# Gathering embedding rows set by set, with the grams spread over the layers, later w3 and w4 loads, and bias rows spread by TensorE

**Profiler page.** How to read it: one execution, slowest core, us unless ns; L and a number is a source line. 1 busy time by engine, 2 the same in 40 slices (tenths; PEclk the granted TensorE clock), 3 DMA queues, 4 the chain that set the end, 5 groups by cost and what they waited for, 6 DMA issues and landing times.

```text
span 195.7 us, 3866 instructions
## 1 busy us (share of the span) xinstructions
PE 161.7 (83%) x1745; PEld 124.3 (64%) x1745; DVE 64.3 (33%) x91; ACT 49.1 (25%) x79; POOL 105.0 (54%) x111
## 2 busy tenths in 40 slices
PE   2999995126149999996999998799899779999983
PEld 1334431014139988874898886699788568988852
DVE  3032704423144542320536140352613133422211
ACT  3355679104025212011231110133111013111110
POOL 3787877878777787777777777777400000000000
PEclk9999999755555999999699999999999999999999
DMA  3998878699734333244443334343300000000000
GB/s 93 323 265 253 268 217 249 169 259 304 231 53 57 53 48 55 53 54 54 55 57 57 54 50 56 55 55 54 48 0 0 3 3 3 0 0 0 0 3 0
DMA packets 8323, 17.68 MB, mean 90 GB/s; under 512 B 2677, under 2 KB 3961, under 8 KB 8178
## 3 DMA queue, kind: packets, MB, share of 16 engines
q0 software_dynamic: 3328, 6.82, 22.4%
q1 hardware_dynamic: 4978, 10.60, 16.8%
HBM read 17.41 MB, written 0.00 MB: 89 GB/s over the span
## 4 chain that ended last, share of the span: by engine, by line
PE 67%; POOL 14%; issue 10%; DMA 4%; DVE 2%; ACT 1%; DVEq 0%
PE mp L401 23%; POOL rows L281 14%; PE tp L368 12%; PE mp L424 11%; PE gp L344 7%; PE gp L333 5%; PE mp L436 4%; DMA rows<-in_emb,row_of 3%; PE tp L381 2%; PE gp L357 1%; DMA idx<-in_cat_idx 1%; DVE xb L622 1%; DVE zt L616 1%; PE gp L381 0%; DVE z L655 0%
## 5 line engine op out<-in xcount | busy, mean ns | idle before, releaser
L281 POOL DMA_INDIRECT rows<-in_emb,row_of x104 | 104.2, 1001 | 33.9 <-issue 30.8
L333 PE MATMUL gp<-ident,rows 128*128 128x128 f32 x104 | 17.7, 295 | 11.5 <-DMA rows<-in_emb,row_of 11.4
L368 PE MATMUL tp<-xt,w 117*128 117x128 f32 x192 | 26.5, 292 | 0.7 <-ACT xt L509 0.7
L401 PE MATMUL mp<-w2h,a1h 128*128 128x512 f32 x64 | 26.0, 407 | 0.7 <-DVE z L655 0.7
L368 PEld LDWEIGHTS tp<-xt,w 117*128 117x128 f32 x192 | 25.0, 206 | 1.5 <-issue 0.9
L401 PE MATMUL mp<-w2l,a1h 128*128 128x512 f32 x64 | 25.6, 400 | 0.0
L401 PE MATMUL mp<-w2h,a1l 128*128 128x512 f32 x64 | 25.4, 398 | 0.0
L333 PEld LDWEIGHTS gp<-ident,rows 128*128 128x128 f32 x104 | 13.8, 153 | 15.9 <-DMA rows<-in_emb,row_of 13.2
L344 PE MATMUL gp<-zt 128*32 128x27 f32 x1024 | 13.6, 205 | 11.7 <-issue 10.8
L344 PEld LDWEIGHTS gp<-zt 128*32 128x32 f32 x1024 | 11.9, 120 | 14.6 <-issue 13.7
L616 DVE COPY zt<-gp 128x512 f32<-128x512 f32 x12 | 12.6, 1047 | 17.7 <-PE gp L333 17.7
(11 more groups left out here) (64 smaller groups left out, 158.9 us busy)
## 6 DMA issues: line engine op xcount, KB each, us to landing
w<-in_wt SPq DMA_DIRECT2D x13, 512.0 KB, 4.8
rows<-in_emb,row_of POOLq DMA_INDIRECT x104, 3.4
w<-in_wt SPq DMA_DIRECT2D x3, 468.0 KB
bc<-in_rows SPq DMA_DIRECT2D x1, 1024.0 KB, 11.2
wd_sb<-in_wd SPq DMA_DIRECT2D x1, 512.0 KB, 3.2
w1d<-in_wt SPq DMA_DIRECT2D x1, 512.0 KB, 5.5
wdf_sb<-in_wdf SPq DMA_DIRECT2D x1, 128.0 KB, 3.2
idx<-in_cat_idx SPq DMA_DIRECT2D x1, 52.0 KB, 2.1
```

Source lines behind the costliest of these rows:

```text
L281: pool.indirect_dma_start(out=rows[:, n % RING, :], out_offset=None, in_=emb.rearrange("c v e -> (c v) e"), in_offset=bass.IndirectOffsetO ...
L333: last = pe.transpose(gp[:, 2 + g % 2, n * P:(n + 1) * P], rows[:, (N_CAT * t + f0 + n) % RING, :], ident[:])
L368: last = pe.matmul(tp[:, m // 4, (m % 4) * P:(m % 4 + 1) * P], w1[0:PC, k, m * P:(m + 1) * P], xt[0:PC, k, :], start=(k == 0), stop=(k == ...
L401: last = pe.matmul(mp[:, h, :], a[:, k, :], w[:, k, cols], start=(k == 0 and part == 0), stop=(k == M1 - 1 and part == 2))
```

**Starting point.**

| What | us |
|---|---|
| median of three runs | 197.6 |
| the profiled execution's own time | 197.5 |
| its span | 195.7 |
| TensorE matmuls, busy | 161.7 (83% of the span) |
| TensorE weight loads, busy (beside the matmuls) | 124.3 |
| GpSimd, busy | 105.0 |
| VectorE (DVE), busy | 64.3 |
| ScalarE (ACT), busy | 49.1 |

**Computes.**

```python
fm = emb_table[jnp.arange(N_CAT)[None, :], cat_idx]
h = jax.nn.relu(dense_x @ Wd1 + bd1)            # 13 -> 512
h = jax.nn.relu(h @ Wd2 + bd2)                  # 512 -> 256
dense = jax.nn.relu(h @ Wdf + bdf)              # 256 -> 128
Z = jnp.concatenate([fm, dense[:, None, :]], axis=1)    # 27 vectors of 128
S = jnp.einsum('bie,bje->bij', Z, Z)            # the grams
iu, ju = np.triu_indices(N_CAT + 1, k=1)
interactions = S[:, iu, ju]                     # 351 pairs
x = jnp.concatenate([interactions, dense], axis=-1)
x = jax.nn.relu(x @ Wt1 + bt1)                  # 479 -> 1024
x = jax.nn.relu(x @ Wt2 + bt2)                  # 1024 -> 1024
x = jax.nn.relu(x @ Wt3 + bt3)                  # 1024 -> 512
x = jax.nn.relu(x @ Wt4 + bt4)                  # 512 -> 256
return jax.nn.sigmoid(x @ Wo + bo)
```

**Patch.**

- The rows are gathered in another order. The tile's 128 samples are taken as four sets of 32. One gather of 128 rows now brings four categories for 32 samples; six such blocks and half of a shared one make a set (the shared one has the last two categories of two sets). The number of gathers stays at 104. The indices are laid out for this in memory, and the row offsets are built on DVE and GpSimd.
- The transposes come in eight groups of four, three, four and two blocks. The grams of a set (a quarter of the tile's) are put behind its groups, under layers 1, 2 and 3 of the tile before (`GRAMS_1` to `GRAMS_3`).
- The layer 3 turn and layer 4 of tile 0 go under layer 1 of tile 1, as they did for the later tiles.
- The w3 loads wait for the last gather of tile 0 and then for one another; w4 waits for the last of them. The w1 loads also go one after another.
- The bias rows come as one row of 8 KB, which TensorE spreads over the partitions with four matmuls against a row of ones; DVE copies the result.

```diff
-ZG = 4
-Z_GROUPS = [(f, min(ZG, N_CAT - f)) for f in range(0, N_CAT, ZG)]
-NG = len(Z_GROUPS)
-ACT_ZT, DVE_ZT = 5, 3
+SETS = 4
+SET = P // SETS
+BF = P // SET
+SET_BLOCKS = 6
+BLOCKS = N_CAT
+SET_COLUMNS = TILES * SETS * SET_BLOCKS
+GROUP_BLOCKS = [4, 3, 4, 2] * 2
+NG = len(GROUP_BLOCKS)
+GROUP_FROM = [sum(GROUP_BLOCKS[:g]) for g in range(NG)]
+ACT_ZT, DVE_ZT = 5, 6
 
 RING = 38
 
 
 
 PRODUCTS_2, PRODUCTS_3 = 6 * M1, 3 * M2
-FEATURES_1 = [{1: [0], 3: [1], 6: [2]}, {0: [0], 1: [1], 4: [2]}, {0: [0], 1: [1], 3: [2], 7: [3]}, {}]
-FEATURES_2 = [{10: [3], 32: [4]}, {4: [3], 20: [4], 40: [5]}, {18: [4], 40: [5]}, {}]
-FEATURES_3 = [{2: [5], 16: [6]}, {2: [6]}, {0: [6]}, {}]
-GRAMS_AT = [PRODUCTS_3, 6, 6, PRODUCTS_3]
-PAIRS_AT = PRODUCTS_3 - 3
-
-
-GROUPS_BEFORE_TURN = 8
+FEATURES_1 = [{1: [0], 4: [1]}, {0: [0], 2: [1]}, {0: [0], 1: [1]}, {}]
+FEATURES_2 = [{0: [2], 8: [3], 22: [4], 36: [5]}, {0: [2], 4: [3], 20: [4], 32: [5]}, {0: [2], 2: [3], 14: [4], 26: [5], 44: [6]}, {}]
+FEATURES_3 = [{2: [6], 10: [7]}, {0: [6], 6: [7]}, {2: [7]}, {}]
+GRAMS_1 = [{7: 0}, {5: 0}, {5: 0}, {}]
+GRAMS_2 = [{14: 1, 42: 2}, {10: 1, 40: 2}, {8: 1, 34: 2}, {}]
+GRAMS_3 = [{16: 3}, {12: 3}, {8: 3}, {}]
+PAIRS_AT = [PRODUCTS_3, PRODUCTS_3, 22, None]
+
+
 TURN_3_AT, LAYER_4_AT = 1, 4
 TURN_2 = PRODUCTS_2 // 2 + 6
...
+
+
+def block_column(t, i):
+
+    u, i = divmod(BLOCKS * t + i, BLOCKS // 2)
+    if i == SET_BLOCKS:
+        return SET_COLUMNS + u
+    return 2 * SET_BLOCKS * u + (i if i < SET_BLOCKS else i - 1)
+
+
+def group_of(i):
+
+    return max(g for g in range(NG) if GROUP_FROM[g] <= i)
 
 
...
+            ones = sb("ones", [1, P], where=start)
+            base = sb("base", [P, TILES * BLOCKS], I32, where=start)
+            step = sb("step", [P, SET_COLUMNS], I32, where=start)
+            quarter = sb("quarter", [P, 1], where=start)
         a1h = sb("a1h", [P, M1, P], F32R)
         a1l = sb("a1l", [P, M1, P], F32R)
...
-            order = "p g q f -> p q g f" if g % 2 == 0 else "p g q f -> p f q g"
-            return zt[:, :, :, f0:f0 + nf].rearrange(order)
-
-        def transposed(g):
-            nf = Z_GROUPS[g][1]
-            order = "p (f q g) -> p q g f" if g % 2 == 0 else "p (f q g) -> p f q g"
-            return gp[:, 2 + g % 2, 0:nf * P].rearrange(order, f=nf, q=Q)
+        def zt_features(j, f0, f1):
+
+            return zt[:].rearrange("p g q f -> p (g q) f")[:, SET * j:SET * (j + 1), f0:f1]
+
+        def transposed(g, n0, nf):
+
+            return gp[:, 2 + g % 2, n0 * SET:(n0 + nf) * SET].rearrange("p (f r) -> p r f", f=nf)
 
         def turned_bank(t, h):
...
-                if c < 2:
-                    sp.wait_ge(w_in[M1 - 2 + c], 16)
+                if c == 0:
+                    sp.wait_ge(w_in[M1 - 1], 16)
                 else:
-                    sp.wait_ge(w1_in[0], 16)
+                    sp.wait_ge(w1_in[c - 1], 16)
                 sp.dma_start(w1[0:PC, c, :], wt1[c * PC:(c + 1) * PC, :]).then_inc(w1_in[c], 16)
+            sp.wait_ge(w1_in[2], 16)
+            sp.dma_start(bias_row[:], rows_in).then_inc(rows_sem, 16)
+            sp.wait_ge(gathered[0][NG - 1], 16 * GROUP_BLOCKS[NG - 1])
             for n in range(M1, SPLIT_LOADS):
-                sp.wait_ge(w1_in[2] if n < M1 + 2 else w_in[n - 2], 16)
+                if n > M1:
+                    sp.wait_ge(w_in[n - 1], 16)
                 load_to_split(n)
+            sp.wait_ge(w_in[SPLIT_LOADS - 1], 16)
             sp.dma_start(w4[:], wt4.rearrange("(k p) n -> p k n", p=P)).then_inc(w4_in, 16)
-            sp.dma_start(bc[:], bass.AP(tensor=rows_in.tensor, offset=rows_in.offset, ap=[[0, P], [1, N_ROWS]])).then_inc(rows_sem, 16)
             sp.wait_ge(probs_ready, 1)
             sp.dma_start(out.rearrange("(t p) c -> t (p c)", p=P), probs[:]).then_inc(out_done, 16)
             sp.wait_ge(out_done, 16)
 
         @block.gpsimd
         def _(pool):
-            pool.iota(base[:], pattern=[[0, TILES], [VOCAB, N_CAT]], base=0, channel_multiplier=0).then_inc(base_made, 1)
+            pool.iota(step[:], pattern=[[0, SETS * TILES], [VOCAB, SET_BLOCKS]], base=0, channel_multiplier=0).then_inc(step_made, 1)
             pool.memset(ident[:], 0.0).then_inc(ident_made, 1)
             pool.wait_ge(ident_made, 1)
             pool.affine_select(out=ident[:], in_=ident[:], compare_op=ALU.not_equal, fill=1.0, base=0,
                                pattern=[[-1, P]], channel_multiplier=1).then_inc(ident_made, 1)
             pool.wait_ge(idx_step, 4)
             for t in range(TILES):
-                for f in range(N_CAT):
-                    n = N_CAT * t + f
...
+                        pool.wait_ge(ft_ready, NG * before + group_of(was) + 1)
+                    c = block_column(t, i)
                     pool.indirect_dma_start(
                         out=rows[:, n % RING, :], out_offset=None, in_=emb.rearrange("c v e -> (c v) e"),
-                        in_offset=bass.IndirectOffsetOnAxis(ap=row_of[:, t, f:f + 1].bitcast(U32), axis=0),
-                    ).then_inc(gathered[t % 2][f // ZG], 16)
+                        in_offset=bass.IndirectOffsetOnAxis(ap=row_of[:, c:c + 1].bitcast(U32), axis=0),
+                    ).then_inc(gathered[t % 2][group_of(i)], 16)
 
         @block.tensor
         def _(pe):
...
 
-                f0, nf = Z_GROUPS[g]
-                pe.wait_ge(gathered[t % 2][g], 16 * nf * (t // 2 + 1))
+                i0, nb = GROUP_FROM[g], GROUP_BLOCKS[g]
+                pe.wait_ge(gathered[t % 2][g], 16 * nb * (t // 2 + 1))
                 if g == 2:
                     pe.wait_ge(zt_act, ACT_ZT * t + 1)
                 elif g == 3:
-                    pe.wait_ge(zt_dve, DVE_ZT * t + 1)
+                    pe.wait_ge(zt_dve, DVE_ZT * t + 2)
                 elif g == 4:
                     pe.wait_ge(zt_act, ACT_ZT * t + 3)
                 elif g == 5:
-                    pe.wait_ge(zt_dve, DVE_ZT * t + 2)
+                    pe.wait_ge(zt_dve, DVE_ZT * t + 3)
                 elif g == 6:
                     pe.wait_ge(zt_act, ACT_ZT * t + 4)
-                for n in range(nf):
-                    last = pe.transpose(gp[:, 2 + g % 2, n * P:(n + 1) * P], rows[:, (N_CAT * t + f0 + n) % RING, :], ident[:])
+                elif g == 7:
+                    pe.wait_ge(zt_dve, DVE_ZT * t + 5)
+                for n in range(nb):
+                    last = pe.transpose(gp[:, 2 + g % 2, n * P:(n + 1) * P], rows[:, (BLOCKS * t + i0 + n) % RING, :], ident[:])
                 last.then_inc(ft_ready, 1)
 
-            def grams(t, g0, g1):
-
-                if g0 == 0:
-                    pe.wait_ge(zt_act, ACT_ZT * (t + 1))
-                    pe.wait_ge(zt_dve, DVE_ZT * (t + 1))
-                for g in range(g0, g1):
+            def grams(t, j):
+
+                pe.wait_ge(zt_act, ACT_ZT * t + (2, 3, 4, 5)[j])
+                pe.wait_ge(zt_dve, DVE_ZT * t + (1, 3, 4, 6)[j])
+                for g in range(GROUPS // SETS * j, GROUPS // SETS * (j + 1)):
                     for q in range(Q):
                         c = SQ * (g % 16)
                         last = pe.matmul(gp[SQ * q:SQ * (q + 1), g // 16, c:c + NZ], zt[:, g, q, :], zt[:, g, q, 0:NZ], start=True, stop=True)
-                if g1 == GROUPS:
+                if j == SETS - 1:
                     last.then_inc(gram_ready, 1)
+
+            def bias_rows(c):
+
+                if c == 0:
+                    pe.wait_ge(rows_sem, 16)
+                    pe.wait_ge(zeroed, 3)
+                elif c >= 2:
+                    pe.wait_ge(bc_made, c - 1)
+                pe.matmul(tp[:, c % 2, :], ones[:], bias_row[:, c * 512:(c + 1) * 512], start=True, stop=True).then_inc(row_ready, 1)
 
             def transpose_pairs(t):
...
                         transpose_features(t + 1, g)
+                    if m in GRAMS_1[t]:
+                        grams(t + 1, GRAMS_1[t][m])
...
+                    if t >= 1 and m == TURN_3_AT:
                         turn(t - 1, 2)
-                    if t >= 2 and m == LAYER_4_AT:
+                    if t >= 1 and m == LAYER_4_AT:
                         layer_4(t - 1)
 
             def turn(t, h):
...
                 for n in range(PRODUCTS_2):
                     for g in FEATURES_2[t].get(n, ()):
                         transpose_features(t + 1, g)
+                    if n in GRAMS_2[t]:
+                        grams(t + 1, GRAMS_2[t][n])
+                    if n == PRODUCTS_2 // 2:
+                        at_least(pe, z4_ready, t)
                     if n == TURN_2:
                         turn(t, 0)
                     h, k, part = n // (3 * M1), n % (3 * M1) // 3, n % 3
...
-                    if n == GRAMS_AT[t]:
-                        grams(t + 1, 0, GROUPS)
-                    if n == PAIRS_AT and GRAMS_AT[t] < PRODUCTS_3:
+                    if n in GRAMS_3[t]:
+                        grams(t + 1, GRAMS_3[t][n])
+                    if n == PAIRS_AT[t]:
```

(84 more changed lines are left out.)

**Effect.** Change in run time: -5.5%.

The changed kernel takes 186.94 us, the median of four runs (186.43 to 187.54), against 197.94 us for the kernel before beside it; the ratio is 0.9452, with a 95% interval of 0.9402 to 0.9501. The profiled execution took 186.43 us with a span of 184.6 us, 11.1 us less than before.

A forecast was written before the change was run, and what follows sets the result against it. Bound by the gathers, then one serial chain, where the change acts first. Head 5.5, later holes 6.1, idle and low clock 1, less 1 for gathers: 11.6 us, so 197.6 becomes 186.0 us, range 180.5 to 192.0.

The forecast's parts named there:

- The holes come from TensorE running out of fetched instructions: In every burst of grams: four holes, 10.8 us in all, should mostly close once each burst is cut into four.
- The last gather of tile 0 lands 2.5 us sooner, and the head loses 9.7 us up to layer 1: In the head: 4.7 us of hole, 2.5 us of grams and a gather about 2.5 us sooner, together 9.7 us.
- The w3 loads land at 58 us: Before layer 2 of tile 0: four loads start at about 42 us, one after another, at 4 us each.
- the head keeps 5.5 us: Up to layer 2 of tile 0: it starts near 62.5 us, so 5.5 of the 9.7 us remain.
- The forecast's gate: Before layer 2 of tile 0: ACT and DVE take layer 1's outputs only after splitting the last w3 load.
- Behind it 6.1 us of holes: In later tiles: their three holes are given back, 10.8 - 4.7 = 6.1 us.
- 1 of idle time and low clock between tiles 0 and 1: Between tiles 0 and 1: about 1 us of idle and low clock is gained.
- The loss to the gathers' pace: At layer 3 of tile 2: tile 3's last rows land near 142.5 us, wanted around 141; some 1 us returns.
- The way to a slower kernel: Before layer 2: w3 loads over 7 us each, holes again around the quarters, 199 us; chance of slower 0.04.

**Why the prediction was right, and where its steps were off.**

The forecast was 186.0 us, between 180.5 and 192.0; 186.94 us were measured. The main cause of the gain is that each tile's burst of 256 gram matmuls (as the trace counts them, two to a gram) and as many weight loads was cut into four with long matmuls between. The bursts had four holes of 10.8 us in all, called issue in the profile; the changed kernel has none. Three of them, 1.95 + 1.73 + 2.42 = 6.1 us, stand behind the start of tile 0's layer 2, and 7.7 us were gained there; the fourth, 4.67 us, is part of the head's gain, of which other things let only 3.4 us through.

- *The holes come from TensorE running out of fetched instructions in a row of very short ones.* Right. With only the last two bursts of the old kernel cut, their holes vanished and those of the two whole bursts stayed (6.9 us in two). With the changed kernel's grams put back into one burst, 5.0 us of holes came back in three, and the time rose to 194.8 us. The traces' transfers of instructions name the cause: all 17 holes in five traces end 1.26 to 1.61 us after a 16 KB transfer of the instruction queue has landed, and in the kernel before and its variants they stand at the same instructions of each burst. What wasn't foreseen is that the holes vary with that landing: the head's was 4.67, 5.22, 1.64 and 2.50 us in four traces with the old burst there, and absent in the changed kernel with its grams in one burst, where a transfer landed 0.1 us before the burst began. This fits the spread of the old kernel's times, 191.8 to 202.4 us, beside 186.4 to 187.5 us for the changed one; that it explains all of the spread is argued, not shown. The Trainium skill, Runtime: NRT & Kernel Launch, section "Instruction fetch mechanics", tells of a fetch in blocks of 16 KiB whose cost is mostly hidden; the size agrees, and in these bursts the cost isn't hidden.
- *The last gather of tile 0 lands 2.5 us sooner, and the head loses 9.7 us up to layer 1.* The landing was right (45.1 to 42.7 us). But layer 1 started at 54.13 and not at 49.1 us: the four bias matmuls, priced at nothing in the forecast, took 7.19 us at a granted clock of 0.50 (1.2 GHz) and stood ahead of the last transposes, 5.3 us on the path. Moved into an idle stretch ahead of them, they let layer 1 start at 48.40 us.
- *The w3 loads land at 58 us, ACT and DVE take layer 1's outputs only behind the last split, layer 2 starts at 62.5 and the head keeps 5.5 us.* The landing was nearly right (59.0 us), but this was not what held layer 2 back. It started at 64.47 us, and from the start of layer 1 at 54.13 us up to there TensorE never waits: layer 1 itself, begun late and run at a granted clock of 0.50 up to 59.7 us, sets the start. With the w3 splits moved behind layer 1, layer 2 started no earlier (65.12 us). The forecast's gate is real and stands right beside: with the bias matmuls moved away and layer 1 begun at 48.40 us, TensorE waited 4.2 us for DVE behind the last w3 split, and layer 2 started at 63.52 us. So the head kept 3.4 us instead of 5.5.
- *What the missed term cost.* Next to nothing in the total, and this is luck: the two gates stand side by side and each hides the other. The kernel with the bias matmuls moved took 186.8 us, and with the w3 splits moved behind layer 1 instead 186.7 us; with both moved it took 183.6 us.
- *Behind it 6.1 us of holes, plus 1 of idle time and low clock between tiles 0 and 1, less 1 for the gathers.* 7.7 us were measured. About 1.4 us belong to layer 4 of tile 0, now under the next layer 1: put back, the kernel took 188.4 us. The old kernel also ran at a granted clock of 0.50 from 94.5 to 97.9 us, behind its hole between tiles 0 and 1, and the changed one at 1.00 from 59.7 us on. These parts come to more than 7.7 us, and no run separates them. The loss to the gathers' pace was 0.3 us of waits, not 1. That limit was real, only not yet reached: with both gates of the head gone, layer 2 started 6.3 us earlier, TensorE waited 4.5 us for rows, and 3.3 us were kept.
- *What paces the gathers.* Not only the 1.25 us from one to the next. Twelve issues in the changed kernel took 1.09 to 1.97 us instead of 0.94, eleven of them beside a DVE operation with two inputs in SBUF. With the twelve weight subtractions left out on top of the two moves, the last gather started at 133.4 instead of 139.9 us, and the time was 179.4 us. The Trainium skill, SBUF — State Buffer, section "SBUF: two separate sides", says that such a DVE operation and a GpSimd operation that reads SBUF exclude each other; the trace agrees, with 1.92 us for an issue begun 0.12 us after the start of a subtraction of 1.22 us.

The way to a slower kernel (w3 loads of over 7 us each, new holes around the quarters) didn't come: the four loads took 16.3 us together in the changed kernel, about 4.1 us each, and there were no holes.

**What to carry to other kernels.**

Look for "issue" time inside runs of very short TensorE instructions, and put long matmuls between them before anything else is tuned; where that time varies, so does the kernel's. The times of the instruction transfers in the trace tell whether it is a wait for instructions. When an edit to a chain frees nothing, look for a second gate beside it and move both: here 0.1 and 0.3 us alone became 3.3 us together. Price every small operation that is put ahead of the last arrival, at the granted clock that the trace shows for that stretch: four bias matmuls cost 7.19 us there at 0.50 and 3.88 us earlier at 1.00.

**What the runs showed of the hardware.**

- TensorE can run out of instructions in a burst of very short ones. All 17 holes, of 1.06 to 5.22 us, end 1.26 to 1.61 us after a 16 KB transfer of the instruction queue has landed. Their length isn't reproducible: 0 to 5.2 us for the burst of tile 0. Pieces of 64 matmuls with long matmuls between had none.
- A gather that asks for one row some 110 times in 128 takes the DMA engines almost twice as long: share 0.39 against 0.21 for the same bytes, with the rows spread or with four categories mixed. The median landing fell from 3.4 to 2.8 us with mixed categories and to 2.6 us with spread rows. The set-by-set order of the changed kernel has the same figures (0.22, 2.7 us); what this is worth in its time was not measured by itself.
- A gather's issue on GpSimd is held up by DVE operations with two SBUF inputs, up to 1 us each time; in the kernel of 183.6 us the issues over 1.05 us make 7.3 us of excess over the usual 0.94 us, and 0.6 us with the subtractions left out.
